# Padding the keys to 384, and stacking high and low halves in layer 0's output projection

## What was changed

- Keys are padded from 375 to 384 columns, so that every score unit loads 128 columns of weights. The pads of kh0, kl0 and KA are zeroed once; the others are copied with their rows.
- The constant row (1024) of K0 and KB is filled by DMA from a small tile, no longer by GpSimd. Rows 65 to 127 of KB and qB are zeroed once by DMA, and the second product of a layer 1 score takes all 128 rows.
- Layer 0's output is written twice into each block of 32 partitions. The high part is multiplied by a column that is 0 in the first half of the block and 1 in the second, and the subtraction leaves the high half above the low half in one tile, o0. The weights stand twice too. The projection is four products.
- For that, normalise0 copies the 16 rows twice with a second stream_shuffle, and multiplies in SBUF.
- Row maxima of heads 8 to 11 of layer 1: one quad on half arrays with high halves, in the order 10, 11, 8, 9, behind the last key tile and ahead of a value tile that is no longer split.
- transpose_x of layer 0 stands behind score unit 8 and half of value tile 5, and the first body makes output halves ahead of query halves.

```diff
--- before.py
+++ after.py
@@ -81,6 +81,7 @@
     assert C == 2 * P and D1 == 64 and T <= P and 2 * P < S <= 3 * P
     KT = C // P
     CH = [(c * P, min(P, S - c * P)) for c in range(3)]
+    SPAD = 3 * P
     TOKENS = ((0, 64), (64, T - 64))
     G = 4 * T
     NPROB = 6
@@ -106,6 +107,8 @@
 
         ident = sb("ident", [P, P], F32)
         ones = sb("ones", [P, P], F32)
+        plain = sb("plain", [P, SPAD], F16)
+        low_rows = sb("low_rows", [P, 1], F32)
         wraw0 = sb("wraw0", [P, 10, C], F32)
         wt0 = sb("wt0", [P, 10, C], F16)
         wsum = sb("wsum", [P, 4], F32)
@@ -128,14 +131,14 @@
         ctxh = sb("ctxh", [P, 2, KT, S], F16)
         ctxl = sb("ctxl", [P, 2, KT, S], F16)
         k32 = [sb("k32_0", [P, 2, S], F32), sb("k32_1", [P, 4, S], F32)]
-        K0 = sb("K0", [P, 8, S], F16)
+        K0 = sb("K0", [P, 8, SPAD], F16)
         q0 = sb("q0", [P, 8, 2, T], F16)
-        KR = sb("KR", [P, KT, S], F16)
+        KR = sb("KR", [P, KT, SPAD], F16)
         QR = sb("QR", [P, KT, 2, T], F16)
-        kh0 = sb("kh0", [P, KT, S], F16)
-        kl0 = sb("kl0", [P, KT, S], F16)
-        KA = sb("KA", [P, H, S], F16)
-        KB = sb("KB", [P, H, S], F16)
+        kh0 = sb("kh0", [P, KT, SPAD], F16)
+        kl0 = sb("kl0", [P, KT, SPAD], F16)
+        KA = sb("KA", [P, H, SPAD], F16)
+        KB = sb("KB", [P, H, SPAD], F16)
         qA = sb("qA", [P, H, T], F16)
         qh1 = sb("qh1", [P, 2, 4, T], F16)
         qB = sb("qB", [P, H, T], F16)
@@ -167,7 +170,7 @@
         on0 = on0.rearrange("p (s t) -> p s t", t=T)
         o32_0 = sb("o32_0", [P, 4, T], F32)
         oh0 = sb("oh0", [P, 4, T], F16)
-        ol0 = sb("ol0", [P, 4, T], F16)
+        o0 = sb("o0", [P, 4, T], F16)
         rcp1 = sb("rcp1", [P, H], F32)
         on1 = sb("on1", [P, H * D1], F32)
         o32_1 = sb("o32_1", [P, 8, T], F32)
@@ -183,6 +186,10 @@
         setup_pool = sem("setup_pool")
         setup_ones = sem("setup_ones")
         setup_fill = sem("setup_fill")
+        plain_ok = sem("plain_ok")
+        k0_row = sem("k0_row")
+        kb_fill = sem("kb_fill")
+        wo_twice = sem("wo_twice")
         w_sum = sem("w_sum")
         gam_mm = sem("gam_mm")
         gam_ok = sem("gam_ok")
@@ -236,15 +243,16 @@
         rcp0_done = sem("rcp0_done")
         o32_0_ready = sem("o32_0_ready")
         oh0_ready = sem("oh0_ready")
-        ol0_ready = sem("ol0_ready")
+        o0_ready = sem("o0_ready")
         rcp1_done = sem("rcp1_done")
         oh1_ready = sem("oh1_ready")
         ol1_ready = sem("ol1_ready")
         out_stored = sem("out_stored")
 
         N_KEY_CONST_DMA = 4 + 2
-        N_CONST_DMA = 4 + 1 + 1
-        QUADS = 8
+        N_CONST_DMA = 8 + 4 + 1 + 1
+        QUADS = 12
+        ROWS1 = tuple(range(8)) + (10, 11, 8, 9) + tuple(range(12, H))
 
         block = ctx.enter_context(nc.Block())
 
@@ -299,6 +307,8 @@
             sp.dma_start(lngp[:], ln_g).then_inc(key_const_in, 16)
             sp.dma_start(lnbp[:], ln_b).then_inc(key_const_in, 16)
             load_w0(2, WvT0)
+            sp.wait_ge(plain_ok, 1)
+            sp.dma_start(K0[96:97, :, :], plain[0:1, :].unsqueeze(1).to_broadcast([1, 8, SPAD])).then_inc(k0_row, 16)
             sp.wait_ge(pad_zero, 1)
             wo_heads = WoT0.rearrange("(s j d) n -> j d s n", j=4, d=16)
             for j in range(4):
@@ -311,8 +321,13 @@
                              w.rearrange("(k p) n -> p k n", p=P)).then_inc(w1_in[i % 2], 16)
 
             load_w1(0, wk1)
+            sp.wait_ge(setup_ones, 1)
             for j in range(4):
-                sp.dma_start(bvp[32 * j:32 * j + 16, :], bv[j]).then_inc(const_in, 16)
+                for rows in (32 * j, 32 * j + 16):
+                    sp.dma_start(bvp[rows:rows + 16, :], bv[j]).then_inc(const_in, 16)
+            with nc.allow_non_contiguous_dma(reason="64 single numbers, once"):
+                for j in range(4):
+                    sp.dma_start(low_rows[32 * j + 16:32 * j + 32, :], ones[0:16, 0:1]).then_inc(const_in, 16)
             sp.dma_start(nwp[:], norm_w).then_inc(const_in, 16)
             sp.dma_start(bob[0:T, :], bo.broadcast_to([T, C])).then_inc(const_in, 16)
 
@@ -385,12 +400,25 @@
                     rows1(b)
                 if m is not None and m < LAST:
                     load_x(m + 1)
+                if b is None:
+                    sp.wait_ge(w0_ok, 4)
+                    for j in range(4):
+                        sp.dma_start(wt0[32 * j + 16:32 * j + 32, 6:10, :], wt0[32 * j:32 * j + 16, 6:10, :]
+                                     ).then_inc(wo_twice, 16)
                 if m is not None:
                     gather_rows0(m)
                     gather_queries0(m)
                     gather_keys0(m)
                 if m is not None and m < LAST:
                     load(m + 1)
+                if b is None:
+                    rest = slice(65, P)
+                    sp.dma_start(KB[rest, :, :], plain[rest, :].unsqueeze(1).to_broadcast([P - 65, H, SPAD])
+                                 ).then_inc(kb_fill, 16)
+                    sp.dma_start(KB[64:65, :, :], plain[0:1, :].unsqueeze(1).to_broadcast([1, H, SPAD])
+                                 ).then_inc(kb_fill, 16)
+                    sp.dma_start(qB[rest, :, :], plain[rest, 0:T].unsqueeze(1).to_broadcast([P - 65, H, T])
+                                 ).then_inc(kb_fill, 16)
                 if n is not None:
                     double_queries1(n)
                 if m is not None:
@@ -530,28 +558,21 @@
                         pe.wait_ge(max_done[0], b * H + 4 * i)
                     for q in range(4):
                         r = slice(32 * q, 32 * q + 32)
-                        pe.matmul(row_bank(q), QR[r, t, head, :], KR[r, t, :], start=True, stop=True,
+                        pe.matmul(row_bank(q), QR[r, t, head, :], KR[r, t, 0:S], start=True, stop=True,
                                   tile_position=(32 * q, 0)).then_inc(max_full[0], 1)
 
             def rows1(heads, b):
 
-                pe.wait_ge(qh1_ready, b * 2 + 1 + heads[0] // 8)
-                taken(pe, f"K1.{heads[-1] // 2}", b)
-                if heads[0] > 0:
-                    pe.wait_ge(max_done[1], b * H + heads[0])
+                pe.wait_ge(qh1_ready, b * 2 + 1 + min(heads) // 8)
+                taken(pe, f"K1.{max(heads) // 2}", b)
+                if min(heads) > 0:
+                    pe.wait_ge(max_done[1], b * H + min(heads))
                 elif b < LAST:
                     pe.wait_ge(max_done[0], (b + 1) * H + H)
                 for h in heads:
                     r = slice(64 * (h % 2), 64 * (h % 2) + 64)
-                    pe.matmul(row_bank(h % 4 if h < QUADS else h % 2), qh1[r, h // 8, h % 8 // 2, :], KA[r, h, :],
+                    pe.matmul(row_bank(h % 4 if h < QUADS else h % 2), qh1[r, h // 8, h % 8 // 2, :], KA[r, h, 0:S],
                               start=True, stop=True, tile_position=(64 * (h % 2), 0)).then_inc(max_full[1], 1)
-
-            def row1(h, b):
-
-                pe.wait_ge(qA1_in, b * 64 + 64)
-                pe.wait_ge(k_lo[1], b * H + h + 1)
-                pe.wait_ge(max_done[1], b * H + (h - 3 if h < QUADS + 2 else h - 1))
-                pe.matmul(row_bank(h % 2), qA[:, h, :], KA[:, h, :], start=True, stop=True).then_inc(max_full[1], 1)
 
             def transpose_max1(b):
                 bank, full = take("mT1", b)
@@ -569,20 +590,20 @@
             def scores(layer, u, b, after0=False):
 
                 g, c = u // 3, u % 3
-                at, rows = CH[c]
+                keys = slice(P * c, P * c + P)
                 if u >= 2:
                     pe.wait_ge(exp_done[layer], b * 12 + u - 1)
                 elif layer == 1 and after0:
                     pe.wait_ge(exp_done[0], b * 12 + 12 + 11 + u)
                 if layer == 0:
                     for i in range(2):
-                        mm = pe.matmul(sps[0:rows, u % 2, 2 * T * i:2 * T * i + 2 * T], K0[0:97, 2 * g + i, at:at + rows],
+                        mm = pe.matmul(sps[:, u % 2, 2 * T * i:2 * T * i + 2 * T], K0[0:97, 2 * g + i, keys],
                                        q0[0:97, 2 * g + i, :, :], start=True, stop=True)
                 else:
                     for i, h in enumerate(heads1(g)):
-                        o = sps[0:rows, u % 2, T * i:T * i + T]
-                        pe.matmul(o, KA[:, h, at:at + rows], qA[:, h, :], start=True, stop=False)
-                        mm = pe.matmul(o, KB[0:65, h, at:at + rows], qB[0:65, h, :], start=False, stop=True)
+                        o = sps[:, u % 2, T * i:T * i + T]
+                        pe.matmul(o, KA[:, h, keys], qA[:, h, :], start=True, stop=False)
+                        mm = pe.matmul(o, KB[:, h, keys], qB[:, h, :], start=False, stop=True)
                 mm.then_inc(s_full[layer], 1)
 
             def weigh(layer, u, b, with_layer0=False):
@@ -623,10 +644,10 @@
             def project_out0(b):
```

(70 more changed lines are left out.)

## What the kernel has to compute

```python
# layer 0: 16 heads of 16, ternary weights (bit_quant), layer norm, biases
xn = layer_norm(x, ln_gamma, ln_beta)
q = xn @ bit_quant(Wq).T + bq
k = context @ bit_quant(Wk).T + bk
v = context @ bit_quant(Wv).T + bv
probs = softmax(einsum('bqhd,bkhd->bhqk', q, k) * 16 ** -0.5)
out = einsum('bhqk,bkhd->bqhd', probs, v).reshape(B, T, C)
x = x + (out @ bit_quant(Wo).T + bo)
# layer 1: 16 heads of 64, RMS norm
var = mean(x ** 2); normed = x * rsqrt(var + 1e-6) * norm_w
q, k, v = split_heads(normed @ wq), split_heads(context @ wk), split_heads(context @ wv)
attn = softmax(einsum('bhqd,bhkd->bhqk', q, k))
x = x + (einsum('bhqk,bhkd->bhqd', attn, v) merged) @ wo
```

## Baseline

| | |
|---|---|
| time, median of 3 | 1579.4 us (1579.34 to 1583.06) |
| the profiled execution, its own time | 1583.86 us |
| its span in the profile | 1582.1 us |
| mean granted TensorE clock | 0.989 of full |
| TensorE products busy | 1532.4 us (97%), 20676 instructions |
| VectorE busy | 1034.9 us (65%) |
| ScalarE busy | 1118.6 us (71%) |
| GpSimd busy | 936.9 us (59%) |
| mean busy share of the DMA engines, 110 to 800 us | 0.34 |
| chain of waits that ended last | TensorE 93%, VectorE 3%, ScalarE 1%, DMA 1% |

### One profiled run, no edit

How to read it: one execution, slowest core, us unless ns; L and a number is a source line. 1 busy time by engine, 2 the same in 40 slices (tenths; PEclk the granted TensorE clock), 3 DMA queues, 4 the chain that set the end, 5 groups by cost and what they waited for, 6 DMA issues and landing times.

```text
span 1582.1 us, 50835 instructions
## 1 busy us (share of the span) xinstructions
PE 1532.4 (97%) x20676; PEld 1110.2 (70%) x20676; DVE 1034.9 (65%) x2657; ACT 1118.6 (71%) x2501; POOL 936.9 (59%) x1035
## 2 busy tenths in 40 slices
PE   3799999999999999999999999999999999999998
PEld 2477667777667777667777667777767777767766
DVE  7676666666666666666666666666666666666642
ACT  3577767777767777767777767777776777776773
POOL 5266666655656655656655656655656655656542
PEclk9799999999999999999999999999999999999998
DMA  5432342332333332343332333333233333233211
GB/s 129 119 66 50 71 78 58 77 69 53 69 77 61 73 68 61 61 77 64 71 68 63 59 77 68 67 69 66 56 77 72 62 68 70 53 76 75 47 36 27
DMA packets 164742, 107.02 MB, mean 68 GB/s; under 512 B 80688, under 2 KB 163744, under 8 KB 164512
## 3 DMA queue, kind: packets, MB, share of 16 engines
q1 hardware_dynamic: 164512, 103.79, 32.3%
HBM read 21.32 MB, written 3.67 MB: 16 GB/s over the span
## 4 chain that ended last, share of the span: by engine, by line
PE 93%; DVE 3%; issue 1%; ACT 1%; DMA 1%; POOL 0%; POOLq 0%; ACTq 0%; DVEq 0%
PE proj L493 16%; PE proj L507 15%; PE ops L608 12%; PE proj L643 6%; PE sps L584 6%; PE sps L585 5%; PE ops L601 5%; PE sps L579 5%; PE proj L519 5%; PE mps L533 2%; PE mps L441 2%; PE mps L546 2%; PE proj L458 2%; PE proj L629 2%; PE mps L554 2%; PE ops L458 1%
## 5 line engine op out<-in xcount | busy, mean ns | idle before, releaser
L1332 POOL TENSOR_TENSOR KA<-k,KA 64x375 f16<-64x375 f32 x512 | 474.4, 927 | 347.1 <-ACT k L850 319.5
L907 ACT ACTIVATE prob<-sps 128x448 f32<-128x448 f32 (+1 forms) x768 | 396.5, 539 | 136.3 <-PE sps L585 73.1
L1117 DVE TENSOR_REDUCE mx<-mps 112x1 f32<-112x375 f32 x640 | 323.2, 542 | 195.7 <-PE mps L546 128.4
L849 ACT ACTIVATE KA<-proj 64x375 f16<-64x375 f32 x512 | 243.8, 476 | 159.5 <-PE proj L493 156.4
L584 PE MATMUL sps<-qA,KA 128*128 128x112 f16 (+1 forms) x1536 | 203.1, 217 | 2.8 <-DMA qB<-mT 2.0
L585 PE MATMUL sps<-qB,KB 65*128 65x112 f16 (+1 forms) x1536 | 202.0, 216 | 0.0
L608 PE MATMUL ops<-V,prob 128*64 128x65 f32 (+3 forms) x6144 | 201.5, 222 | 0.0
L608 PEld LDWEIGHTS ops<-V,prob 128*64 128x64 f32 (+3 forms) x6144 | 188.1, 131 | 12.9 <-issue 6.3
L1117 DVE TENSOR_REDUCE mx<-sps 112x1 f32<-112x375 f32 x384 | 190.4, 537 | 0.0
L584 PEld LDWEIGHTS sps<-qA,KA 128*128 128x128 f16 (+1 forms) x1536 | 160.7, 111 | 33.8 <-issue 8.1
L493 PE MATMUL proj<-ctxh,wh 128*128 128x375 f16 x512 | 167.1, 326 | 0.5 <-ACT k L850 0.5
(11 more groups left out here) (134 smaller groups left out, 3161.7 us busy)
## 6 DMA issues: line engine op xcount, KB each, us to landing
KB<-KA SPq DMA_DIRECT2D x64, 375.0 KB, 6.2
qA<-qh SPq DMA_DIRECT2D x128, 112.0 KB, 2.5
ctx<-in_ctxT SPq DMA_DIRECT2D x32, 375.0 KB, 5.6
K<-kh SPq DMA_DIRECT2D x64, 187.5 KB, 4.9
q<-qh SPq DMA_DIRECT2D x64, 112.0 KB, 2.9
KR<-kh SPq DMA_DIRECT2D x128, 46.9 KB, 2.0
K<-kl SPq DMA_DIRECT2D x32, 187.5 KB, 4.9
x<-in_x SPq DMA_DIRECT2D x32, 112.0 KB, 2.2
```

The costliest lines, as they stand in the source:

```text
L849: nc.scalar.activation(KA[r, 2 * t + half, :], bank[r, 0:S], ACT.Copy)
L907: nc.scalar.activation(prob[0:rows, u % NPROB, :], sps[0:rows, u % 2, 0:G], ACT.Exp, scale=SCALE1 if layer else SCALE0).then_inc(exp_done[ ...
L1117: nc.vector.tensor_reduce(mx[layer][0:T, at:at + 1], bank, AX.X, ALU.max).then_inc(max_done[layer], 1)
L1332: nc.gpsimd.tensor_tensor(out, a, hi, ALU.subtract).then_inc(done, 1)
```

## A guess before measuring

The prediction took TensorE to bound the kernel, its products busy for 97% of the span. Its terms, 14 + 8 + 4 + 2 + 1 = 29 us, gave 1550 us, with 1540 to 1564 us as the range.

## Timing with the edit

Change in run time: -2.5%.

The changed kernel takes 1541.3 us (median of 4, 1539.9 to 1542.1) against 1581.0 us before: a ratio of 0.9747, 95% interval 0.9730 to 0.9764. That is 39.7 us less. The profiled execution took 1540.73 us, its span is 1539.0 us.

A forecast was written before the change was run, and what follows sets the result against it.

The forecast's parts named there:

- the main mechanism: TensorE, about 47 us a batch: what leaves its program leaves the time, as long as no feeder becomes late.
- The output projection: Layer 0's output projection: four products instead of eight, 0.44 us instead of 0.88 us, 14 us over 32 batches.
- I charge nothing: Second shuffle on VectorE, about 0.4 us twice a batch, and later maxima: 0 us charged, given their margins.
- a late x: Slower case: second shuffle delays x's halves and queries; with held scores 1 us lost per batch, about 1583 us; slower 0.03.
- The quad: Layer 1's rows of heads 8 to 11: 0.46 us instead of 0.81 us, 11 us at most, 8 counted.
- The later maxima: Slower case: maxima of heads 10 and 11 hold the next scores; with late x about 1583 us; slower 0.03.
- Padding: Weight loads of score units: 128 columns take 99 ns, 119 take 135 ns; 4 us counted.
- only the first load of a unit is bare: Score units' weight loads: only the first counts, up to 36 ns in eight units a batch; others run under products.
- The upper bound of the estimate: Padding of score units: eight bare first loads a batch at up to 36 ns, 9 us at most.
- Full rows: Layer 1's short products of 112 columns: full rows may close their spacing a little, 2 us.
- Unit 8 and the first body: An earlier score unit 8 and a leaner first body give perhaps 1 us.

## Afterwards

### Why the prediction held, and which of its terms did not

The prediction gave 1550 us with a range of 1540 to 1564 us; the kernel took 1541.3 us, near the low end. The direction, the bound and the main mechanism were right: TensorE's program is the time, and shortening it by 1.05 us a batch, from 47.31 to 46.26 us, gave 30 us of the 40 us between two marks that lie 29 batches apart. The main cause of the measured outcome is that shorter program. Undone one by one, its parts lengthen the batch by 0.21 us (stacking high and low halves in layer 0's output projection), 0.26 us (the quad of row maxima), 0.26 us (padding to 128 columns), 0.18 us (full rows) and 0.23 us (x transposed later): 1.14 us in sum, against 1.05 us for all together. Most of the difference is counted twice: with 119 columns of weights a unit of layer 1's scores takes 439 ns with 128 rows in its second products and 436 ns with 65 (in the kernel before), so full rows gain nothing there, while they gain 19 ns on 128 columns. Several parts also share one wait.

The sum of the prediction, 29 us, was too small because of these terms. That the time still lies in the range owes something to luck: the stacking was forecast too high by about as much as the padding and the full rows together were forecast too low.

**The output projection, forecast at 14 us.** The products went as forecast, from 0.876 to 0.439 us a batch. The step that failed is "I charge nothing" for the second shuffle, which VectorE needs to write the output twice. With the stacking undone, the kernel took 1549.1 us, 7.8 us more and not 14; the batch was 0.21 us longer, 6.4 us over 31 batches. The forecast looked at the output halves, which it had with 1.5 us to spare, and not at what else stands behind the shuffle on VectorE: the high half of the next batch's x. That one became late, and TensorE waited for layer 0's queries: unit 2 of layer 1's scores with that wait took 0.631 us with the stacking and 0.403 us without. The rival way named in the prediction, a late x, was real, at a quarter of its price of 1 us a batch; 0.31 us of delay on VectorE were enough, because x had less than 0.1 us to spare.

**The quad, forecast at 8 us.** In the batch it was 0.26 us, 8 us over 31 batches, so the term held for the steady state. With the four heads one by one again, the kernel took 1553.2 us, 11.9 us more: 1.5 us came on top in the first body, where the single products wait for a DMA of 3.23 us that the quad does not need, and 1.6 us of the trace's span are clock, as its last output projection took 4.48 us in place of 2.87 us. The later maxima held no score unit up in the changed kernel: the first two score units behind them take 385 ns before and after.

**Padding, forecast at 4 us.** It was 0.26 us a batch, 8.1 us over 31 batches: with 119 columns in every third unit again the kernel took 1549.5 us, 8.2 us more. The step that failed is that only the first load of a unit is bare and the others run under products. In layer 0 each unit lost exactly one bare load, 240 against 202 ns. In layer 1 a unit took 439 against 393 ns, because its products of 112 columns start 55.8 ns apart behind loads of 119 columns and 49.1 ns apart behind loads of 128; just one of its four such units also had a bare load. The upper bound of the estimate, 9 us from eight bare loads, came near the measured value by chance.

The difference between the loads is that of the page "TensorE: Matmul & The Clock Gate" of the Trainium skill, section "Weight-path perf modes", which has the fast load only for a full 128 columns of a type that is not float32; the traces agree, with 98 ns against 136 ns.

**Full rows, forecast at 2 us.** With 65 rows in the second product of layer 1's scores the kernel took 1548.4 us, 7.1 us more, of which 0.18 us a batch, 5.5 us over 31 batches, are seen in the batches. A unit of eight products of 112 columns then takes 412 ns; with 128 rows it takes 393 ns. The load itself is as long for 65 rows as for 128 (98 ns each), so the 2.4 ns a product lie between the products.

**Unit 8 and the first body, forecast at 1 us.** This was two things, and both were missed. The transposition of x stood where x was not normalised yet; moved behind unit 8 and half a value tile, it no longer waits. Back in its old place the kernel took 1547.9 us, 6.6 us more, and unit 7 with its wait 498 against 293 ns. The trace before had it, in the 0.44 us between the starts of unit 7 and of the transposition, for two products that need 0.2 us together:

```profile
801.19 0.35 PE L579 MATMUL sps<-q,K 97*128 97x224 f16 x2
801.63 0.38 PE L466 MATMUL mps<-ident,xn 112*128 112x112 f32 x2
```

And the start was 5 us shorter because GpSimd no longer writes 6000 elements into one partition. With the two memsets of the constant rows put back the kernel took 1547.0 us, 5.7 us more, and the first long run of layer 1's value products began 4.9 us later, with nearly the same time per batch behind it (46.29 against 46.26 us). VectorE's operation on two columns then lasts 4.54 us in place of 0.17 us, and ends with the 5.21 us memset of GpSimd. The timelines of the kernel before showed it outright, on GpSimd and on VectorE:

```profile
18.09 5.09 POOL L1325 MEMSET KB<- 1x6000 f16 x1
```

```profile
18.78 4.42 DVE L1168 TENSOR_SCALAR thr<-gam 128x2 f32<-128x2 f32 x1
```

That one engine holds the other off is stated by the page "SBUF — State Buffer" of the Trainium skill, section "Who interferes with whom": whichever takes the port pair that VectorE and GpSimd share first keeps it for the whole instruction, and tensor_scalar is among the operations that can want it. The trace with the memsets put back agrees, by the end of the short operation 0.02 us behind that of the memset.

That run began 5.9 us earlier in the changed kernel than in the kernel before; the 1 us beyond the memsets, with the new order of output and query halves in the first body, is not put down to a single edit by any run. Not explained by an edit are at least 3 us of the difference between the two traces, in their last 25 us, where the traced execution before had a lower granted clock.

### What to carry to other kernels

On an engine that hardly waits, count every exposed transition: weight loads of 119 columns in eight units, a product on fewer rows, a transposition 0.2 us too early, each was worth 5 to 8 us here and showed in the trace before as a distance between starts. A load that runs beside products is not free when the products are short: check the distance between their starts. When work is added to an engine off the path, look at everything that stands behind it in that engine's order, not only at what the new work feeds. If an operation of two columns takes 4 us, look at what the neighbouring engine runs at that time, and try a DMA for long fills of one partition. Before you put a small difference between two traces down to an edit, compare the same products at their ends, because the clock may differ there.

### What the runs showed of the hardware

- With 112 columns of data and 128 of weights, eight products whose row counts alternate between 128 and 65 start 51.5 ns apart, with 128 rows throughout 49.1 ns apart, though the weight loads are equally long. Whether the few rows or the change between two row counts costs the 2.4 ns was not tried. With 119 columns of weights they start 54.9 ns apart with 128 rows throughout and 54.5 ns apart where the row counts alternate.
- A GpSimd memset of one partition took 5.21 us for 6144 float16 elements and 2.65 us for 3072, and one of 128 partitions x 768 float32 elements took 0.74 us: in these three its time goes by the elements in a partition (0.85 to 0.96 ns each) and not by how many partitions it fills.
- A load of 119 columns of float16 weights took 136 ns, one of 128 columns 98 ns.
